# Three banks for the turned rows of the last chunks, one addition moved to VectorE, a state input dropped, and a power moved ahead of a bias addition

## The chip, the cores and the metric

The program runs on all 8 cores of one Trainium2 chip. Every core runs the same instructions and none talks to another. The time is the device time of the slowest core in microseconds (us).

TensorE (PE in the rows; PEld for its weight loads), VectorE (DVE), ScalarE (ACT), GpSimd (POOL) and SyncE (SP) each take their instructions in program order. They meet through semaphores, which the kernel increments and waits for by hand.

## The reference

The model has four layers over x of shape (16, 512, 128), each with a residual and a layer norm ahead of it: a graph attention, a Mamba-2 block, a graph ODE, and a mixture of eight experts. The change touches the end of the first and the second. What matters of the second, for each of 16 batches cut into 4 chunks of 128 rows:

```python
Y_diag = jnp.einsum('bcln,bcsn,bhcls,bcshp->bclhp', Cc, Bc, Lmat, xdt)
states = jnp.einsum('bcln,bhcl,bclhp->bchpn', Bc, decay_states, xdt)
# scan over chunks: each chunk sees the state that the chunks before it left (prevs)
Y_off = jnp.einsum('bcln,bchpn,bhcl->bclhp', Cc, prevs, jnp.exp(A_cum))
Y = (Y_diag + Y_off + xh * D[:, None]).reshape(Bsz, L, D_INNER)
Y = Y * jax.nn.silu(z)
Y = Y * jax.lax.rsqrt(jnp.mean(Y * Y, axis=-1, keepdims=True) + EPS) * norm_w
out = Y @ W_out
return out @ W_lin + b_lin
```

The state is carried from chunk to chunk inside a batch and starts from zero in the next, so the last chunk's own contribution to the state is read by nobody.

## The kernel before, in words

The program has five stages one after the other: setup, attention, scan (`mamba`), ODE, experts. Each stage is a block of its own, which all engines leave before the next begins. The first three stages are computed in full by every core.

**Scan.** There are Q = 64 chunks, q = 0 to 63. Chunk q belongs to batch b = q // 4 and is its chunk c = q % 4. Each engine has a loop over q, written out by hand, in which work of several chunks is interleaved. For one chunk:

- GpSimd, `scale(q)`: three products of the chunk's rows x: with the step size (L1168, tile `mb_xdt`), with the decay up to the chunk's end (L1169, `mb_xw`, which only the chunk's state product reads), and with D (L1170, `mb_xd`). Each increments `x_scaled` by one.
- TensorE, `outputs(q)`: the state product from `mb_xw` (L913, only where c < 3), the carried part from the state (L918, only where c > 0) and the part within the chunk (L922), into one of two banks `mb_b_y`.
- VectorE, `weigh(q)`: the 128x512 product of the decays and the scores (L1247), which `outputs(q)` reads. `decay(q)` and `state(q)` (L1255, L1270) carry the state on. `decay_off(q)` (L1276) scales the carried part into `mb_y_off`.
- GpSimd, `add_off(q)` (L1179): adds `mb_y_off` to `mb_xd`, for c > 0.
- VectorE, `sum_y(q)` (L1285): adds bank and `mb_xd` into `mb_y`.
- GpSimd, `gate(q)` (L1187): times silu(z). `rms(q)` (L1194): the power -1/2 of the sum of squares that ScalarE's `square(q)` (L1087) made.
- TensorE, `turn_y(q)` (L931): two transposes into the only bank `mb_b_yt`. ScalarE, `keep_y(q)` (L1078), copies them out. TensorE, `finish(q)` (L937), multiplies by the output weights into the same bank. VectorE, `finish(q)` (L1291), adds the result into X.

`turn_y(q)` waits for `x2` to reach q, which is VectorE's `finish(q - 1)`, since the bank is the same. In iteration q of the loops TensorE's order is `outputs(q)`, `finish(q - 3)`, the work that prepares later chunks, `turn_y(q - 2)`. VectorE's is `weigh(q + 1)`, `sum_y(q - 1)`, `decay(q)`, `decay_off(q)`, `state(q)`, `finish(q - 3)`, then the convolution's taps (L1235, into the two banks `mb_b_proj` and from them) of a later batch. GpSimd's is `add_off(q - 1)`, `scale(q + 1)`, `gate(q - 1)`, one `make_rstd` (L104, a 128x4 power for the next stage's norm) where c is 1, `rms(q - 2)`. After the loop GpSimd makes the power of batch 14, and the next stage makes that of batch 15.

From about chunk 58 on there are no taps and no projections left, so the two banks `mb_b_proj` lie idle.

**Attention.** The loops run over batches. At the end of each batch VectorE keeps the variances of the new X (`keep`), GpSimd raises them to -1/2 (`make_rstd`, L104), VectorE normalizes (`norm2`, L502), TensorE turns the result (`transposes2`, L593), ScalarE keeps it (L679), TensorE makes the step-size products (`step_products`, L599), and VectorE keeps those (`keep_dt`, L507). GpSimd's `add_bias(b)` (L405) adds the output bias to X after `norm2(b)` has read it. In the last iterations the order on GpSimd is: power of 14, `add_bias(14)`, power of 15, `add_bias(15)`. On TensorE it is: `step_products(13)`, `transposes2(14)`, `step_products(14)`, `transposes2(15)`, `step_products(15)`.

Of the kernel before, what the change touches and what calls it, by code (L numbers as in the profile page):

```python
# [22 lines left out]
P = 128  # L23
# [3 lines left out]
Q = B * T  # L27
# [303 lines left out]
def attention(nc, m, IN):  # L331
# [7 lines left out]
    with ExitStack() as stack:  # L339
# [38 lines left out]
        with nc.Block() as block:  # L378
# [6 lines left out]
            def _(pool):  # L385
# [23 lines left out]
                for b in range(B + 2):  # L409
                    if 2 <= b:  # L410
                        make_rstd(pool, m, S("stats1_kept"), b - 2).then_inc(S("rstd1"), 1)
                    if 1 <= b and b + 4 < B:
                        norm(b + 4)
                    if m.FIRST <= b + 5 < B:
                        x_rstd(b + 5)
                    if 2 <= b:
                        add_bias(b - 2)
# [313 lines left out]
def mamba(nc, m):  # L731
# [6 lines left out]
    with ExitStack() as stack:  # L738
# [62 lines left out]

        RAMP = 3

        def own_quarter(b):
# [6 lines left out]
        with nc.Block() as block:  # L811
# [39 lines left out]
            def _(pe):  # L851
# [53 lines left out]
                def outputs(q):  # L905
                    b, c = place(q)
                    bank = b_y[q % 2]
                    pe.wait_ge(S("x_scaled"), 3 * q + 2)
                    if c < T - 1:
# [16 lines left out]
                def turn_y(q):  # L926
                    pe.wait_ge(S("y_ready"), q + 1)
                    wait(pe, S("yt_ready"), q)
                    wait(pe, S("x2"), q)
                    for g in range(2):  # L930
                        mm = pe.transpose(b_yt[:, g * P:(g + 1) * P], YG[q % 2][:, g * P:(g + 1) * P], m.IDENT[:, :])  # L931
                    mm.then_inc(S("y_turned"), 1)

                def finish(q):
                    pe.wait_ge(S("yt_ready"), q + 1)
                    for g in range(2):
                        mm = pe.matmul(b_yt[:, 256:384], YT[q % 2][:, g, :], m.WF[:, g, :], start=(g == 0), stop=(g == 1))  # L937
                    mm.then_inc(S("out_product"), 1)
# [75 lines left out]
            def _(act):  # L1014
# [60 lines left out]
                def keep_y(q):  # L1075
                    act.wait_ge(S("y_turned"), q + 1)
                    wait(act, S("out_product"), q - 1)
                    act.activation(YT[q % 2][:, :, :], b_yt[:, 0:256].rearrange("p (g l) -> p g l", g=2), ACT.Copy)\  # L1078
                       .then_inc(S("yt_ready"), 1)
# [76 lines left out]
            def _(pool):  # L1156
                def scale(q):
# [5 lines left out]
                    if q >= 2:  # L1163
# [4 lines left out]
                    pool.tensor_tensor(heads(XDT[k][:, :]), xh, over_heads(m.DTS, q), ALU.mult).then_inc(S("x_scaled"), 1)  # L1168
                    pool.tensor_tensor(heads(XW[k][:, :]), xh, over_heads(m.DD, q), ALU.mult).then_inc(S("x_scaled"), 1)  # L1169
                    pool.tensor_tensor(heads(XD[q % 3][:, :]), xh, m.DH[:, :].unsqueeze(2).broadcast_to([P, HEADS, HD]),  # L1170
                                       ALU.mult).then_inc(S("x_scaled"), 1)

                def add_off(q):

                    if q % T == 0:
                        return
# [39 lines left out]
            def _(dve):  # L1216
# [55 lines left out]
                def decay_off(q):  # L1272
                    dve.wait_ge(S("outputs"), q + 1)
                    if q >= 2:
                        wait(dve, S("off_added"), states_before(q - 1))
                    dve.tensor_tensor(heads(YO[q % 2][:, :]), heads(b_y[q % 2][:, INNER:2 * INNER]), over_heads(m.EA, q),  # L1276
                                      ALU.mult).then_inc(S("off_decayed"), 1)

                def sum_y(q):
                    dve.wait_ge(S("outputs"), q + 1)  # L1280
# [6 lines left out]
                def finish(q):  # L1287
                    dve.wait_ge(S("out_product"), q + 1)
                    dve.wait_ge(S("rms_ready"), q + 1)
                    xq = m.X[:, q * P:(q + 1) * P]  # L1290
                    dve.scalar_tensor_tensor(out=xq, in0=b_yt[:, 256:384], scalar=RS[q % 2][:, 1:2], in1=xq, op0=ALU.mult,  # L1291
                                             op1=ALU.add).then_inc(S("x2"), 1)
# [51 lines left out]
                for q in range(Q + 3):  # L1344
# [10 lines left out]
                    if c < T - 1 and q < Q:  # L1355
                        state(q)
                    if c == 0 and q >= 3:
                        finish(q - 3)
# [802 lines left out]
```

## Time and profile before

| | us |
|---|---|
| median of 3 runs | 706.73 (703.93 to 708.09) |
| the profiled execution, its own time | 705.0 |
| its span, slowest core (core 6) | 703.3 |
| spans of the 8 cores | 693.0 to 703.3 |

Busy shares of the span on core 6: TensorE 88%, VectorE 77%, ScalarE 66%, GpSimd 58%. A row of the timeline gives the start in us from the span's start, the busy us, the engine, the line of the kernel, the operation, what it writes and reads with shapes, the number of instructions merged (x), and in brackets how long the engine sat idle ahead of it and what ended that. Ends of matmuls are modelled, and their weight loads overlap them.

### The profile page before, as it was taken

To read this page: it belongs to the slowest core of one execution; us is meant where nothing else is said; L and a number is where in the kernel's file an instruction comes from. 1 tells how busy PE (TensorE), PEld (TensorE's weight loads), DVE (VectorE), ACT (ScalarE), POOL (GpSimd) and SP (SyncE) were. 2 spreads that over 40 slices of the span, in tenths; PEclk is the share of its full clock that TensorE was granted. 3 is DMA by queue.
4 is the path that set the end of the run, shared out by engine and by line. 5 is a ranking of instruction groups with operands and counts; after the bars stand their busy time and mean duration, and the time that the engine had idled before them with its cause. 6 is when DMAs were issued, how large, how long until landed. Compare 5 with 4: busy or idle time off the path is not lost. (4 is left out here: it accounts for less than half of the span.)

```text
span 703.3 us, 13818 instructions; the slowest of 8 cores (693.0 to 703.3 us)
## 1 busy us (share of the span) xinstructions
PE 617.8 (88%) x3959; PEld 530.4 (75%) x3959; DVE 543.8 (77%) x1561; ACT 460.9 (66%) x944; POOL 408.2 (58%) x574
## 2 busy tenths in 40 slices
PE   3579999999976989999999999999987979987884
PEld 3368998989864778888888888888874567875562
DVE  5338979777757678999999999999964667724896
ACT  1188887878827678888888888888842223405572
POOL 3622554451331378888888998888895452401452
PEclk9989999999976699999999999999995989998898
DMA  7720000000000000000000000000000000000001
GB/s 193 188 73 1 1 1 2 1 1 1 1 1 24 5 9 11 11 11 10 11 12 10 11 12 10 12 11 11 9 1 0 1 0 2 1 0 1 1 1 30
DMA packets 21290, 12.24 MB, mean 17 GB/s; under 512 B 5048, under 2 KB 19360, under 8 KB 21216
## 3 DMA queue, kind: packets, MB, share of 16 engines
q1 hardware_dynamic: 19584, 11.10, 6.3%
q8 instruction: 33, 0.54, 0.3%
q10 hardware_dynamic: 1632, 0.27, 0.2%
q14 instruction: 41, 0.34, 0.2%
HBM read 8.47 MB, written 0.79 MB: 13 GB/s over the span
## 5 line engine op out<-in xcount | busy, mean ns | idle before, releaser
L1235 DVE SCALAR_TENSOR_TENSOR mb_conv<-mb_b_proj,conv_w,mb_conv 128x511 f32<-128x511 f32 (+1 forms) x141 | 104.2, 743 | 7.2 <-ACT mb_conv L1028 4.6
L581 PE MATMUL gat_b_o<-gat_wh,gat_probs_t 128*128 128x128 f32 x512 | 72.1, 285 | 4.8 <-ACT gat_probs_t L669 4.3
L922 PEld LDWEIGHTS mb_b_y<-mb_xdt,mb_seg_exp 128*128 128x128 f32 x512 | 68.8, 195 | 3.6
L1187 POOL TENSOR_TENSOR mb_y_gated<-mb_y,mb_z 128x256 f32<-128x256 f32 x64 | 51.7, 808 | 33.7 <-DVE mb_y L1285 32.7
L581 PEld LDWEIGHTS gat_b_o<-gat_wh,gat_probs_t 128*128 128x128 f32 x512 | 65.4, 200 | 6.2 <-ACT gat_probs_t L669 6.1
L922 PE MATMUL mb_b_y<-mb_xdt,mb_seg_exp 128*128 128x64 f32 x512 | 65.4, 272 | 0.0
L1247 DVE TENSOR_TENSOR mb_seg_exp<-mb_seg_exp,mb_xh 128x512 f32<-128x512 f32 x64 | 56.2, 879 | 5.9 <-ACT mb_seg_exp L1061 5.9
L1168 POOL TENSOR_TENSOR mb_xdt<-mb_xh,dt 128x256 f32<-128x256 f32 x64 | 40.6, 634 | 24.6 <-ACT mb_xh L1073 17.3
L1061 ACT ACTIVATE mb_seg_exp<-mb_b_seg 128x512 f32<-128x512 f32 x64 | 38.3, 598 | 18.4 <-PE mb_b_seg L887 17.5
L1170 POOL TENSOR_TENSOR mb_xd<-mb_xh,d_wide 128x256 f32<-128x256 f32 x64 | 48.0, 751 | 0.0
L654 ACT ACTIVATE gat_leaky<-gat_masked,gat_wh 128x512 f32<-128x512 f32 x64 | 45.5, 716 | 2.1
L1750 ACT ACTIVATE ode_z_turned<-ode_b_z 128x512 f32<-128x512 f32 x16 | 9.6, 597 | 56.1 <-PE ode_b_z L91 56.1
L937 PE MATMUL mb_b_yt<-mamba_w_out_lin,mb_yt 128*128 128x128 f32 x256 | 43.9, 296 | 2.6 <-ACT mb_yt L1078 2.6
L663 ACT ACTIVATE gat_probs<-gat_leaky,gat_exp_bias 128x512 f32<-128x512 f32 x64 | 45.5, 714 | 0.0
L1169 POOL TENSOR_TENSOR mb_xw<-mb_xh,dt_decay_out 128x256 f32<-128x256 f32 x64 | 45.3, 708 | 0.0
L1835 POOL TENSOR_TENSOR ex_hw<-ex_r,router_wide 128x512 f32<-128x512 f32 x16 | 24.8, 1551 | 35.2 <-ACT ex_r L1947 21.2
L432 DVE CUSTOM_DVE_ANT_0 gat_masked<-gat_b_s,neg_mask 128x512 f32<-128x512 f32 x64 | 40.2, 684 | 5.2 <-PE gat_b_s L559 5.2
L1078 ACT ACTIVATE mb_yt<-mb_b_yt 128x256 f32<-128x256 f32 x64 | 24.1, 376 | 27.9 <-PE mb_b_yt L931 27.9
L390 POOL TENSOR_TENSOR rstd<-rstd,minus_half 128x4 f32<-128x4 f32 x10 | 10.5, 1046 | 53.1 <-DVE rstd L476 53.1
L405 POOL TENSOR_TENSOR X<-X,b_lin_wide 128x512 f32<-128x512 f32 x16 | 20.3, 1270 | 35.1 <-DVE mamba_h L502 33.9
L937 PEld LDWEIGHTS mb_b_yt<-mamba_w_out_lin,mb_yt 128*128 128x128 f32 x256 | 36.4, 200 | 5.3 <-ACT mb_yt L1078 4.1
L1194 POOL TENSOR_TENSOR mb_rms<-mb_rms,minus_half 128x1 f32<-128x1 f32 x64 | 38.1, 595 | 3.8 <-ACT mb_square L1087 3.6
(333 smaller groups left out, 1988.4 us busy)
## 6 DMA issues: line engine op xcount, KB each, us to landing
X<-in_x SPq DMA_DIRECT2D x16, 256.0 KB, 6.3
mb_ct<-mb_xbc SPq DMA_DIRECT2D x16, 128.0 KB, 2.2
seg_rows_in<-cum_rows SPq DMA_DIRECT2D x128, 2.0 KB
adj<-in_adj SPq DMA_DIRECT2D x4, 256.0 KB, 4.8
w<-in_L_ffn_W SPq DMA_DIRECT2D x2, 512.0 KB
seg_rows_in<-cum_rows SPq DMA_DIRECT2D x64, 4.0 KB
w<-in_L_ffn_Wo SPq DMA_DIRECT2D x1, 512.0 KB
out<-ex_out SPq DMA_DIRECT2D x2, 256.0 KB, 2.4
```

Source lines behind the costliest of these rows:

```text
L432: dve.tensor_tensor_reduce(ZM[u][:, t, :], b_s2[:, :], m.NEGM[:, t, :], 1.0, 3 * NEG, ALU.add, ALU.max, TOP[u][:, t:t + 1]).then_inc(S("ma ...
L581: mm = pe.matmul(b_o[u][:, t * P:(t + 1) * P], PT[t % 2][:, s, :], WH[b % RING][:, s, 0:128], start=(s == 0), stop=(s == T - 1))
L654: act.activation(V[:, t, :], ZM[u][:, t, :], ACT.Prelu, bias=WH[b % RING][:, t, 128:129], alpha=LEAK)\
L663: act.activation(PS[u][:, t, :], V[:, t, :], ACT.Exp, bias=BIAS[u][:, 1, t:t + 1], accum_out=SUM[b % RING][:, t:t + 1]).then_inc(S("exped" ...
L922: mm = pe.matmul(bank[:, HD * h:HD * h + HD], ES[q % 4][:, h, :], XDT[q % 2][:, HD * h:HD * h + HD], start=True, stop=True)
L937: mm = pe.matmul(b_yt[:, 256:384], YT[q % 2][:, g, :], m.WF[:, g, :], start=(g == 0), stop=(g == 1))
L1168: pool.tensor_tensor(heads(XDT[k][:, :]), xh, over_heads(m.DTS, q), ALU.mult).then_inc(S("x_scaled"), 1)
L1169: pool.tensor_tensor(heads(XW[k][:, :]), xh, over_heads(m.DD, q), ALU.mult).then_inc(S("x_scaled"), 1)
L1170: pool.tensor_tensor(heads(XD[q % 3][:, :]), xh, m.DH[:, :].unsqueeze(2).broadcast_to([P, HEADS, HD]), ALU.mult).then_inc(S("x_scaled"), 1)
L1187: pool.tensor_tensor(YG[q % 2][:, 0:INNER], Y[q % 2][:, :], ZS[b % 2][:, c, :], ALU.mult).then_inc(S("y_ready"), 1)
L1235: op = dve.scalar_tensor_tensor(out=dst, in0=bank_of(b, k)[:, 0:N - back], scalar=m.CW[:, g, 3 - back:4 - back], in1=dst, op0=ALU.mult, op ...
L1247: dve.tensor_tensor(es, es, XH[q % 3][:, 320:448].unsqueeze(1).broadcast_to([P, HEADS, P]), ALU.mult).then_inc(S("m_ready"), 1)
```

## The change

With T = 4 and Q = 64, LATE is 58. It does four things.

1. Chunks 58 to 63 take the bank for `turn_y`, `keep_y` and both `finish` from three in turn: `mb_b_yt` and the two of `mb_b_proj`. Their `turn_y` waits for the last tap and the last gate input to be done, and for `x2` to reach q - 2 and no longer q.
2. For chunks 58, 59, 61, 62 and 63 the addition of the carried part moves from GpSimd to VectorE, behind `state(q)` in the same iteration and ahead of `finish(q - 3)`.
3. In every batch's last chunk (16 of 64) the product `mb_xw` isn't made. The semaphore counts are kept, and `outputs` there waits for one product fewer.
4. In attention, the power of batch 15 is issued right behind that of batch 14 and ahead of `add_bias(14)`.

```diff
                 for b in range(B + 2):
-                    if 2 <= b:
+                    if 2 <= b <= B:
                         make_rstd(pool, m, S("stats1_kept"), b - 2).then_inc(S("rstd1"), 1)
+                    if b == B:
+                        make_rstd(pool, m, S("stats1_kept"), b - 1).then_inc(S("rstd1"), 1)
...
+        LATE = Q - T - 2
+
+        def yt_bank(q):
+            return b_yt if q < LATE else (b_yt, *b_pj)[q % 3]
...
-                    pe.wait_ge(S("x_scaled"), 3 * q + 2)
+                    pe.wait_ge(S("x_scaled"), 3 * q + (2 if c < T - 1 else 1))
...
                 def turn_y(q):
                     pe.wait_ge(S("y_ready"), q + 1)
-                    wait(pe, S("yt_ready"), q)
-                    wait(pe, S("x2"), q)
+                    if q < LATE:
+                        wait(pe, S("yt_ready"), q)
+                        wait(pe, S("x2"), q)
+                    else:
+                        pe.wait_ge(S("conv_ready"), 3 * B)
+                        pe.wait_ge(S("z_ready"), 2 * B)
+                        pe.wait_ge(S("x2"), q - 2)
...
-                    pool.tensor_tensor(heads(XW[k][:, :]), xh, over_heads(m.DD, q), ALU.mult).then_inc(S("x_scaled"), 1)
+                    last = q % T == T - 1
+                    if not last:
+                        pool.tensor_tensor(heads(XW[k][:, :]), xh, over_heads(m.DD, q), ALU.mult).then_inc(S("x_scaled"), 1)
                     pool.tensor_tensor(heads(XD[q % 3][:, :]), xh, m.DH[:, :].unsqueeze(2).broadcast_to([P, HEADS, HD]),
-                                       ALU.mult).then_inc(S("x_scaled"), 1)
+                                       ALU.mult).then_inc(S("x_scaled"), 2 if last else 1)
 
                 def add_off(q):
 
-                    if q % T == 0:
+                    if q % T == 0 or q >= LATE:
                         return
...
+                def add_off(q):
+                    dve.wait_ge(S("off_decayed"), states_before(q))
+                    dve.wait_ge(S("x_scaled"), 3 * q + 3)
+                    dve.tensor_tensor(XD[q % 3][:, :], XD[q % 3][:, :], YO[q % 2][:, :], ALU.add).then_inc(S("off_added"), 1)
+
...
                     if c < T - 1 and q < Q:
                         state(q)
+                    if c and LATE <= q < Q:
+                        add_off(q)
                     if c == 0 and q >= 3:
                         finish(q - 3)
```

TensorE's and VectorE's `finish` and ScalarE's `keep_y` name `yt_bank(q)` where they named `b_yt`, and differ in nothing else.

## Rows read from the trace of the kernel before

**Rows 1.** Cores: span and mean granted clock of two of the eight.

```profile
core 3: 702.0 us, clock 0.946
...
core 6: 703.3 us, clock 0.938
```

**Rows 2.** Busy time by stretch, core 6: us, engines in turn, granted clock last but two.

```profile
250.00:505.00 255.00, 245.60 (x1713) 218.75 (x1713) 242.03 (x521) 217.57 (x452) 223.57 (x327) 1.00 0.04 10
505.00:541.00 36.00, 28.52 (x173) 24.47 (x171) 20.56 (x65) 14.86 (x43) 29.54 (x42) 0.82 0.02 5
```

**Rows 3.** Timeline, core 6, one steady iteration with c = 2.

```profile
398.40 0.68 DVE L1247 TENSOR_TENSOR mb_seg_exp<-mb_seg_exp,mb_xh 128x512 f32<-128x512 f32 x1
398.42 1.13 POOL L1169 TENSOR_TENSOR mb_xw<-mb_xh,dt_decay_out 128x256 f32<-128x256 f32 x1
...
400.74 0.22 ACT L1087 ACTIVATION_READ_ACCUMULATOR mb_square<-mb_y_gated 128x1 f32 x1
...
401.03 0.55 POOL L1194 TENSOR_TENSOR mb_rms<-mb_rms,minus_half 128x1 f32<-128x1 f32 x1
```

**Rows 4.** Group by line, whole span: count, busy us, mean ns, idle before.

```profile
L1179 POOL TENSOR_TENSOR mb_xd<-mb_xd,mb_y_off 128x256 f32<-128x256 f32 x48 | 35.6, 741 | 1.1 <-DVE mb_y_off L1276 1.1
```

**Rows 5.** Timeline, DVE, ahead of the loop: 128x256 from two SBUF tiles.

```profile
216.71 0.42 DVE L1317 TENSOR_TENSOR mb_seg_exp<-mb_seg_exp,mb_xd 128x256 f32<-128x256 f32 x1
```

**Rows 6.** Waits of DVE between 508 and 541 us, core 6.

```profile
DVE mb_y L1285 <- POOL mb_xd L1179: 4.6, 3, 2.0
...
DVE mb_y L1285 <- PE mb_b_y L922: 1.4, 1, 1.4
```

**Rows 7.** Timeline, DVE, end of the scan, core 6.

```profile
527.61 0.42 DVE L1270 TENSOR_TENSOR mb_state<-mb_state,mb_b_cs 64x256 f32<-64x256 f32 x1
528.07 0.35 DVE L1291 SCALAR_TENSOR_TENSOR X<-mb_b_yt,mb_rms,X 128x128 f32<-128x128 f32 x1
...
538.74 0.86 DVE L1301 BATCH_NORM_STATS2 mb_stats<-X 128x6 f32<-128x128 f32 x4
...
541.36 0.35 DVE L1291 SCALAR_TENSOR_TENSOR X<-mb_b_yt,mb_rms,X 128x128 f32<-128x128 f32 x1 [1.28 <-PE mb_b_yt L937]
```

**Rows 8.** Timeline, PE, end of the scan, core 6.

```profile
528.57 0.66 PE L931 MATMUL mb_b_yt<-ident,mb_y_gated 128*128 128x128 f32 x2 [2.28 <-DVE X L1291]
529.02 1.06 PE L918 MATMUL mb_b_y<-mb_state,mb_xbc 128*128 128x256 f32 x2
529.88 1.81 PE L922 MATMUL mb_b_y<-mb_xdt,mb_seg_exp 128*128 128x64 f32 x8
531.48 1.17 PE L937 MATMUL mb_b_yt<-mamba_w_out_lin,mb_yt 128*128 128x128 f32 x4
...
542.42 1.09 PE L1692 MATMUL ode_b_x<-X,own_rows_turned 128*64 128x512 f32 x1 [1.10 <-PEq L110]
```

**Rows 9.** Busy time by stretch, core 6, columns as in rows 2.

```profile
542.40:548.20 5.80, 5.78 (x10) 1.84 (x12) 5.63 (x15) 3.34 (x6) 1.98 (x3) 0.50 0.00 1
```

**Rows 10.** Timeline, PE, end of the scan, core 3.

```profile
530.97 0.60 PE L918 MATMUL mb_b_y<-mb_state,mb_xbc 128*128 128x256 f32 x2
531.40 1.00 PE L922 MATMUL mb_b_y<-mb_xdt,mb_seg_exp 128*128 128x64 f32 x8
...
541.40 1.94 PE L1692 MATMUL ode_b_x<-X,own_rows_turned 128*64 128x512 f32 x2 [1.10 <-PEq L110]
```

**Rows 11.** Timeline, POOL, end of the scan, core 6.

```profile
534.02 0.73 POOL L1187 TENSOR_TENSOR mb_y_gated<-mb_y,mb_z 128x256 f32<-128x256 f32 x1 [1.07 <-PE mb_b_yt L931]
...
535.25 1.02 POOL L104 TENSOR_TENSOR rstd<-rstd,minus_half 128x4 f32<-128x4 f32 x1
```

**Rows 12.** Timeline, end of the attention, core 6.

```profile
205.94 1.87 PE L599 MATMUL gat_b_turn<-mamba_in_w,mamba_HT 128*128 128x4 f32 x8 [0.69 <-ACT mamba_HT L679]
206.34 1.11 DVE L502 TENSOR_SCALAR gat_h<-X,mean_var,rstd 128x128 f32<-128x128 f32 x4 [2.27 <-POOL rstd L104]
...
207.67 1.09 PE L593 MATMUL gat_b_pt<-ident,gat_h 128*128 128x128 f32 x4
```

More of the change, by code:

```diff
@@ L927, in turn_y @@
                     pe.wait_ge(S("y_ready"), q + 1)
-                    wait(pe, S("yt_ready"), q)
-                    wait(pe, S("x2"), q)
+                    if q < LATE:
[5 more added lines that the diff above has]
+                        pe.wait_ge(S("x2"), q - 2)
                     for g in range(2):
-                        mm = pe.transpose(b_yt[:, g * P:(g + 1) * P], YG[q % 2][:, g * P:(g + 1) * P], m.IDENT[:, :])
+                        mm = pe.transpose(yt_bank(q)[:, g * P:(g + 1) * P], YG[q % 2][:, g * P:(g + 1) * P], m.IDENT[:, :])
                     mm.then_inc(S("y_turned"), 1)
@@ L936, in finish @@
                     for g in range(2):
-                        mm = pe.matmul(b_yt[:, 256:384], YT[q % 2][:, g, :], m.WF[:, g, :], start=(g == 0), stop=(g == 1))
+                        mm = pe.matmul(yt_bank(q)[:, 256:384], YT[q % 2][:, g, :], m.WF[:, g, :], start=(g == 0), stop=(g == 1))
                     mm.then_inc(S("out_product"), 1)
@@ L1077, in keep_y @@
                     wait(act, S("out_product"), q - 1)
-                    act.activation(YT[q % 2][:, :, :], b_yt[:, 0:256].rearrange("p (g l) -> p g l", g=2), ACT.Copy)\
+                    act.activation(YT[q % 2][:, :, :], yt_bank(q)[:, 0:256].rearrange("p (g l) -> p g l", g=2), ACT.Copy)\
                        .then_inc(S("yt_ready"), 1)
@@ L1290, in finish @@
                     xq = m.X[:, q * P:(q + 1) * P]
-                    dve.scalar_tensor_tensor(out=xq, in0=b_yt[:, 256:384], scalar=RS[q % 2][:, 1:2], in1=xq, op0=ALU.mult,
+                    dve.scalar_tensor_tensor(out=xq, in0=yt_bank(q)[:, 256:384], scalar=RS[q % 2][:, 1:2], in1=xq, op0=ALU.mult,
                                              op1=ALU.add).then_inc(S("x2"), 1)
```

## The prediction

> **What bounds the kernel now.** I read the view of the cores first: the time is that of the slowest, and cores 6 and 3 lie at 703.3 and 702.0 us [rows 1], so a gain that core 6 alone has is worth 1.3 us at most. The busy time by stretch comes next. In the scan's steady part, 250 to 505 us, TensorE is busy for 245.6 of 255 us and VectorE for 242.0, at clock 1.00; from 505 to 541 us they fall to 28.5 and 20.6 of 36 us, and GpSimd, with 29.5, is the busiest [rows 2]. So the end of the scan is a place where the engines wait for each other, and the waits tell for what. VectorE's `sum_y` waited three times, 4.6 us, for GpSimd's addition of the carried part, and once 1.4 us with TensorE named [rows 6]. TensorE had long made those outputs by then, so I put this one down to the same addition. TensorE's `turn_y(60)` waited 2.28 us for VectorE's `finish(59)`, the reader of the only bank, with `outputs(63)` queued behind it [rows 8].
>
> The granted clock was 1.00, 2.4 GHz, in the steady part, and 0.82 in the mean from 505 to 541 us [rows 2]: (1 - 0.82) / 0.5 x 36 = 13 us at the lower level, 1.2 GHz, so from about 528 us on, within that wait. The ODE stage's first 5.8 us still ran at 0.50 [rows 9]. On core 3 the same L922 group took 1.00 us where core 6 needed 1.81 [rows 8, 10], so the clock fell there only later.
>
> **Part 3, the dropped product: nothing.** It frees GpSimd of 16 instructions, one per batch, in the iteration with c = 2. There it took 1.13 us, part of which was waiting, since `weigh` on VectorE began 0.02 us earlier and ran 0.68 us [rows 3]. GpSimd next stops at `rms`, which starts at 401.03, just behind ScalarE's accumulator read of `square` (400.74 + 0.22) [rows 3]. ScalarE doesn't depend on the dropped product, so GpSimd starts `rms` at the same time and the rest of the batch is as before. The cover is this `rms` wait. `outputs` isn't held by the product either, since it is made one iteration ahead. Bounds over 15 batches: 0.1 us gained or lost in each when instructions shift against each other, 1.5 us either way. I take 0.
>
> **Part 4, the power ahead of the bias: nothing.** VectorE idled 2.27 us for the power of batch 15 before `norm2(15)` at 206.34 [rows 12], and this wait goes. But who is late next is TensorE: the eight products of `step_products(14)` take it from 205.94 to 207.8, and `transposes2(15)` follows at 207.67 (ends are modelled) with no idle time [rows 12]. The four slices of `norm2(15)` were ready from 206.34 + 0.28 on, all by 207.45. They come some 2 us earlier and wait in a buffer. `add_bias(14)` now runs behind the power, beside `norm2(15)`; even if it held that back by its whole length the slices would be in time. The moved step is one instruction, with no transfer, and no SyncE work is passed. At worst the power, now beside `norm2(14)`, blocks it for one slice, 0.28 us: bounds 0 to 0.3 us lost. I take 0.
>
> **Parts 1 and 2, the end of the scan.** I followed each queue from chunk 58.
>
> *Up to `state(62)`.* The four waits of `sum_y` go, 6.0 us [rows 6]. That of chunk 62, 1.3 of them, lies behind `state(62)`; 4.7 us lie ahead of it. Added there are three additions (58, 59, 61). VectorE did 128x256 from two SBUF tiles in 0.42 us [rows 5], with the semaphore 0.45, in place of GpSimd's 0.741 [rows 4]: 1.35 us. Queued behind each is `finish(q - 3)`, and the next `weigh`; TensorE's `turn_y(57)` and `outputs` wait for these. New waits appear: `decay_off(59)` and `finish(57)` now come before TensorE's products, and additions meet GpSimd's instructions. I put these at 1.15 us in all, by laying the rows out anew. Its bounds are 0.3 and 3.4 us, all of what is left. Net 2.2 us: `state(62)` ended at 528.03 [rows 7] and now ends near 525.8.
>
> *From there to `outputs(63)`.* It started at 529.02, 0.99 us behind `state(62)`, because `turn_y(60)` had waited for `finish(59)` at 528.07 to 528.42 [rows 7, 8]. With its own bank `turn_y(60)` is done before. Left is 0.15 us between engines, so 0.85 us are gained: `outputs(63)` starts near 525.95, 3.05 us earlier. The new waits for the last tap and the last gate input cost nothing: those belong to iterations 56 and 57, and the first late `turn_y` comes in iteration 60.
>
> *From `outputs(63)` to the ODE stage.* Now 529.02 to 542.42, 13.4 us on core 6 [rows 8], and 530.97 to 541.40, 10.4 us on core 3 [rows 10]; most of it is three rounds of `turn_y`, `keep_y` and the two `finish`. After the change these no longer follow each other through one bank, and the last chunk's own chain is left. At full clock: outputs 1.43 (530.97 to 532.40) [rows 10], `decay_off` and the addition 0.9 [rows 5], `finish(60)` 0.35 [rows 7], `sum_y` 0.42, `gate` 0.73 [rows 11], with 0.15 between engines: 4.0 us. Then GpSimd's `rms(62)` 0.55, `make_rstd(13)` 1.02, `rms(63)` 0.55 [rows 3, 11], VectorE's `finish(63)` 0.35: 6.5 us. What is late next is GpSimd's power of batch 14, 1.02 us: it needs the statistics that VectorE makes between `finish(62)` and `finish(63)` (from 538.74 on [rows 7]), so it ends about 0.7 us behind `finish(63)`. Then 0.7 us from the last instruction to the next stage (541.36 + 0.35 to 542.42 [rows 7, 8]). In all 7.9 us. At half clock TensorE is the bound again: outputs 2.67 (529.02 to 531.69), four `finish` at 1.17 and three `turn_y` at 0.66 [rows 8], three copies of 0.4 between them, as other 128x256 tiles take [rows 5], then 0.35 and 0.7: 11.6 us.
>
> **Collisions.** Where `weigh` and the product ran together, the product took 1.13 us [rows 3], of which some 0.5 was waiting: another GpSimd instruction of this size, the addition, takes 0.741 in the mean [rows 4]. If each of the five additions met such a partner they would cost 5 x 0.5 = 2.5 us, where the 1.15 us above hold about 1; the gain below would be 4.5 in place of 6.0 us. I keep this in the range. The Trainium skill, SBUF — State Buffer (under Reading the diagram), says that the port pair that VectorE and GpSimd share is an exclusive lock, which VectorE also takes with two SBUF inputs, and that the later instruction fully blocks. By that rule the moved additions can be held back where a sum from a bank could not, which speaks against this part of the change; the product's 1.13 us agrees with it.
>
> **The sum.** Core 3 at full clock: 3.05 + 10.4 - 7.9 = 5.6 us, so 696.4. Core 6, if its clock falls at the same place: 3.05 + 13.4 - 11.6 = 4.85, so 698.4; at full clock 8.55, so 694.8. The slowest of eight lies near 697.3, 6.0 us less. On the profiled run's own 705.0 us this is 699.0; the median of the runs is 1.7 us above that run, and the same gain gives **700.7 us**.
>
> **Rivals.**
>
> *The clock falls early on a late core.* If core 3 goes to half clock by `outputs(63)`, it gains 3.05 + 10.4 - 11.6 = 1.9 us, ends at 700.1 and is the slowest: 3.2 us less in all, 703.5. For it: core 6 fell in just this place. Against it: it fell in an idle time of 2.28 us, and such a wait is what goes. Chance 0.14.
>
> *The ODE stage starts at full clock.* Now its first 5.8 us run at half, TensorE busy throughout [rows 9]. If the clock no longer fell at the scan's end, 2.9 us more would go: 697.8. Against it: between the stages TensorE idles some 2 us, as long as in the wait in which the clock fell [rows 8]. Chance 0.10.
>
> *The attention wait was on the path.* Then 2 us more go: 698.7. TensorE's gapless row speaks against it. Chance 0.04.
>
> *Slower: the dropped product uncovers a collision in every batch.* `mb_xd` now starts where the product did and can hold `decay` back. VectorE has 13 us of idle time over 15 batches there [rows 2], 0.87 us each, to take such delays up. If three instructions of a batch were held back by 0.5 us each [rows 3], 15 x (1.5 - 0.87) = 9.5 us would come and 6.0 go: 710.2. It decides from 0.87 + 6.0 / 15 = 1.27 us per batch. Against it: GpSimd does less than before, and the time that it frees lies ahead of its `rms` wait. Chance 0.04.
>
> *The moves change nothing.* If `turn_y` was held not by the bank but by GpSimd's `gate`, the end of the scan keeps its pace: 706. The profile names VectorE's `finish` for that wait, 2.28 us [rows 8], so 0.08.
>
> **How the numbers follow.** The forecast has 0.60: 3.6 to 8 us gained, 698.5 to 703. The first rival takes the range up, with the collisions and the bound of 3.4 us; the second takes it down, with the first cores' 694.8 and 696.4: 697.0 to 705.0. About 0.5%, 3.5 us, is what a measurement of this kernel can tell from no change. Faster by more: 0.60 and 0.10 and 0.04 and a little of the first rival, 0.76. Within: 0.19. Slower: 0.05.
>
> **What would show it.** Right: no VectorE `sum_y` behind chunk 58 waits for GpSimd; `turn_y(58)` to `turn_y(63)` never wait for VectorE's `finish`; `outputs(63)` starts 0.2 us behind `state(62)`; from there to the ODE stage 8 us at full clock; the steady part as long as before; attention ends at the same time with `norm2(15)` 2 us earlier. Wrong: clock 0.50 from `outputs(63)` on most cores, additions of 0.9 us on VectorE, or a steady iteration longer than before.

## The result and the profile after

| | before | after |
|---|---|---|
| median of the runs | 706.03 us (703.44 to 708.09, 6 runs) | 697.08 us (695.66 to 698.83, 6 runs) |
| profiled run, its own time | 705.0 us | 697.41 us |
| its span, slowest core | 703.3 us (core 6) | 695.6 us (core 2) |

The ratio is 0.9892, with a 95% interval of 0.9863 to 0.992, which is 7.6 us of 706. The two medians lie 8.95 us apart; 6.0 us had been forecast. In some executions of a kernel the cores of one die ran at a lower clock and took some per cent longer, and these are left out of every ratio. Two further comparisons of the same kernel, told below, gave 0.991 (0.9877 to 0.9943) and 0.9926 (0.9906 to 0.9947).

The view of the cores after, which answers to [rows 1]:

```profile
core 2: 695.6 us, clock 0.947
...
core 5: 687.4 us, clock 0.958
core 6: 695.3 us, clock 0.955
```

Busy time by stretch, core 2 of the changed kernel (us; TensorE, its loads, VectorE, ScalarE, GpSimd; the granted clock is the last but two):

```profile
250.00:505.00 255.00, 245.63 (x1712) 218.75 (x1711) 240.66 (x519) 217.64 (x452) 215.09 (x313) 1.00 0.04 10
505.00:541.00 36.00, 30.32 (x195) 24.16 (x195) 28.31 (x84) 19.64 (x51) 28.82 (x40) 0.95 0.02 5
536.28:542.08 5.80, 5.80 (x16) 2.05 (x18) 5.66 (x15) 3.32 (x6) 1.95 (x3) 0.72 0.01 1
```

The steady part is as before, with 8.5 us less on GpSimd. At the end of the scan the clock is 0.95 in the mean where it was 0.82 [rows 2], and the ODE stage's first 5.8 us run at 0.72 where they ran at 0.50 [rows 9]. So it is on six cores (0.71 to 0.75); on cores 1 and 7 they still ran at 0.50.

VectorE's waits from 508 to 535 us, core 2, which answer to [rows 6]; L1289 is `decay_off`, L1309 `finish`:

```profile
DVE mb_y_off L1289 <- PE mb_b_y L928: 2.8, 4, 1.1
DVE X L1309 <- PE mb_b_proj L948: 1.4, 2, 1.1
DVE X L1309 <- PE mb_b_yt L948: 0.9, 1, 0.9
```

No `sum_y` waits for GpSimd any more. What is left are waits for TensorE, those of `decay_off` in chunks 58, 59, 61 and 63. The timeline of TensorE on the same core, in place of [rows 8] (L942 is `turn_y`, L924 and L928 `outputs`, L948 `finish`):

```profile
526.84 0.38 PE L942 MATMUL mb_b_yt<-ident,mb_y_gated 128*128 128x128 f32 x2
527.99 0.67 PE L924 MATMUL mb_b_y<-mb_state,mb_xbc 128*128 128x256 f32 x2 [0.77 <-DVE mb_state L1283]
528.50 1.00 PE L928 MATMUL mb_b_y<-mb_xdt,mb_seg_exp 128*128 128x64 f32 x8
...
533.50 0.71 PE L948 MATMUL mb_b_yt<-mamba_w_out_lin,mb_yt 128*128 128x128 f32 x4 [0.47 <-ACT mb_yt L1089]
536.28 6.20 PE L1712 MATMUL ode_b_x<-X,own_rows_turned 128*64 128x512 f32 x16 [2.07 <-PEq L110]
```

`turn_y(60)` at 526.84 waits for nothing, and the L928 group takes 1.00 us, so this is full clock. The last instructions of the scan on VectorE and GpSimd, in place of [rows 7, 11]:

```profile
527.42 0.42 DVE L1283 TENSOR_TENSOR mb_state<-mb_state,mb_b_cs 64x256 f32<-64x256 f32 x1
527.88 0.43 DVE L1295 TENSOR_TENSOR mb_xd<-mb_xd,mb_y_off 128x256 f32<-128x256 f32 x1
...
534.37 0.35 DVE L1309 SCALAR_TENSOR_TENSOR X<-mb_b_yt,mb_rms,X 128x128 f32<-128x128 f32 x1
534.54 1.01 POOL L104 TENSOR_TENSOR rstd<-rstd,minus_half 128x4 f32<-128x4 f32 x1 [0.68 <-DVE rstd L1325]
```

GpSimd's power of batch 14 is what ends last now, 0.8 us behind `finish(63)`.

**Lengths by stretch.** The three lengths below come from first rows of the timelines of all eight cores: from ScalarE's first row of the scan to `outputs(63)`; from there to the ODE stage's first product; from there to VectorE's first `own_x` row, which on core 2 after is this:

```profile
612.37 0.69 DVE L1607 TENSOR_TENSOR own_x<-ode_b_x,ode_const 128x512 f32<-128x512 f32 x1 [4.15 <-ACT ode_const L1794]
```

| us | scan up to `outputs(63)`, longest cores | `outputs(63)` to ODE | ODE to `own_x` | sum of these two |
|---|---|---|---|---|
| before | 316.5 to 316.8 (6 cores) | 10.42 to 10.69 (6 cores), 12.61, 13.40 | 77.5 to 78.3 | 88.1 to 91.7, mean 89.1 |
| after | 314.3 to 314.4 (5 cores) | 8.28 to 8.30 (all) | 75.9 to 78.4 | 84.2 to 86.6, mean 85.0 |

The other cores have scans 2.3 to 3.5 us shorter in both kernels; their clock in the scan's first 50 us is 0.84 to 0.88 in the mean, against 0.78 on the longest. So 2.3 us are gained up to `outputs(63)`, and 4.2 us in the mean between there and `own_x`, 6.5 us in all.

The slowest cores of the two traces, core 6 before and core 2 after, lie 7.7 us apart. Of this 2.5 us were gained up to `outputs(63)`, 5.1 in the tail (13.40 to 8.29 us) and 2.2 from the ODE stage to `own_x`; 2.1 were lost ahead of the scan and behind `own_x`, in code that is nearly or wholly the same. The 5.1 us are so many because core 6 of before had the longest tail of the eight. How often such a late core is the slowest is seen in the executions of before that were timed beside the experiments. The slowest core's clock is either 0.936 to 0.939 in the mean, as that of core 6 here (0.938), or 0.943 and more. In the four sets it is the low value in 1 of 24, 6 of 12, 0 of 10 and 8 of 11 executions. In the second and fourth set these took 706.9 us in the mean, the others 704.6 and 703.5. In the change no slowest core is under 0.947. So up to 2 or 3 us of a comparison with before hang on how often a late core came in that set, which is one reason why the ratios of the same change differ.

### The profile page after: what moved, and what is told of

Its sections match the earlier page's. It is cut to its first block and busy times, and to the rows that moved or that the text cites. A ratio compares the mean times of both kernels' runs of the same rounds, so it can differ in the third digit from the quotient of the medians.

```text
span 695.6 us, 13808 instructions; the slowest of 8 cores (687.4 to 695.6 us)
## 1 busy us (share of the span) xinstructions
PE 612.1 (88%) x3959; PEld 527.8 (76%) x3959; DVE 545.0 (78%) x1566; ACT 461.1 (66%) x944; POOL 396.9 (57%) x553
## 5 line engine op out<-in xcount | busy, mean ns | idle before, releaser
L1200 POOL TENSOR_TENSOR mb_y_gated<-mb_y,mb_z 128x256 f32<-128x256 f32 x64 | 53.3, 833 | 34.6 <-DVE mb_y L1303 34.6
L928 PEld LDWEIGHTS mb_b_y<-mb_xdt,mb_seg_exp 128*128 128x128 f32 x512 | 67.9, 193 | 3.4
L928 PE MATMUL mb_b_y<-mb_xdt,mb_seg_exp 128*128 128x64 f32 x512 | 64.6, 269 | 0.0
L1183 POOL TENSOR_TENSOR mb_xd<-mb_xh,d_wide 128x256 f32<-128x256 f32 x64 | 52.0, 813 | 0.0
L948 PE MATMUL mb_b_yt<-mamba_w_out_lin,mb_yt 128*128 128x128 f32 x240 | 39.2, 286 | 1.6 <-ACT mb_yt L1089 1.6
L398 POOL TENSOR_SCALAR gat_h<-X,minus_mean,rstd 128x128 f32<-128x128 f32 x64 | 27.7, 447 | 19.9 <-PE gat_b_turn L554 15.0
L1039 ACT ACTIVATE mb_conv<-mb_b_proj,conv_b,conv_w 128x512 f32<-128x512 f32 x47 | 36.5, 777 | 1.0 <-PE mb_b_proj L91 1.0
L454 DVE COPY gat_probs_t<-gat_b_pt 128x512 f32<-128x512 f32 x16 | 11.1, 692 | 33.1 <-PE gat_b_pt L574 33.1
```

The source lines that it names most:

```text
L928: mm = pe.matmul(bank[:, HD * h:HD * h + HD], ES[q % 4][:, h, :], XDT[q % 2][:, HD * h:HD * h + HD], start=True, stop=True)
L948: mm = pe.matmul(yt_bank(q)[:, 256:384], YT[q % 2][:, g, :], m.WF[:, g, :], start=(g == 0), stop=(g == 1))
L1200: pool.tensor_tensor(YG[q % 2][:, 0:INNER], Y[q % 2][:, :], ZS[b % 2][:, c, :], ALU.mult).then_inc(S("y_ready"), 1)
```

## The experiments

None of these kernels leaves anything of the computation out. A filler is a matmul into an idle bank whose result nobody reads. Ratios are to the kernel before, timed on the same chip. Each length is from one profiled execution. The last column is the sum of the two lengths above, mean of eight cores: 89.1 us before, 85.0 after.

| | kernel | ratio, 95% interval | `outputs(63)` to `own_x`, us |
|---|---|---|---|
| e1 | three banks alone | 1.0006 (0.9992 to 1.002) | 88.8 |
| e2 | addition on VectorE alone | 1.0045 (1.0021 to 1.0069) | 88.6 |
| e3 | dropped product and earlier power alone | 1.0013 (0.9996 to 1.003) | 88.9 |
| e4 | the change | 0.991 (0.9877 to 0.9943) | 84.4 |
| e5 | e1 with fillers in the wait for `state(62)` | 0.9919 (0.989 to 0.9947) | 86.6 |
| e6 | before, with fillers in the wait for `finish(59)` | 0.995 (0.9923 to 0.9976) | 87.6 |
| e7 | change, fillers at the scan's end | 0.985 (0.9821 to 0.9879) | 83.2 |
| e8 | change, two moves on VectorE | 0.9863 (0.9834 to 0.9892) | 82.9 |
| e9 | e8 with four fillers at the scan's end | 0.9907 (0.9881 to 0.9934) | 83.3 |
| e10 | e9, fillers in the ODE stage | 0.9872 (0.985 to 0.9893) | 80.7 |
| e11 | the change | 0.9926 (0.9906 to 0.9947) | 84.8 |
| e12 | e10, fillers in the experts stage | 0.9807 (0.9775 to 0.9839) | 80.5 |

e1 to e4 shared one chip and its runs of before, e5 to e8 a second, e9 to e11 the second again with new runs, e12 ran on a third. The change was timed beside e1 to e3 (as e4) and beside e9 and e10 (as e11), but not beside e5 to e8 and e12.

### The parts one by one (e1 to e4)

e1 keeps the diff's `yt_bank` and the waits of `turn_y`, and nothing else of it:

```diff
+        def yt_bank(q):
+            return b_yt if q < LATE else (b_yt, *b_pj)[q % 3]
```

> The three banks alone; all additions stay on GpSimd, the product for the last chunk is made, the power stays behind the bias. Theory (two separate queues at the scan's end, GpSimd's ahead of outputs(63) and the one bank's behind it): from the start of the scan to outputs(63) 1.0 us shorter than before (316.6 us on a core at full clock, so 315.6), since only turn_y(60)'s wait goes and VectorE still waits for GpSimd; from outputs(63) to the ODE stage 8.8 us in place of 10.4. In all 2.6 us at full clock. Rival (GpSimd bounds the whole end, the bank doesn't matter): under 0.5 us in all, the second stretch stays at 10 us or more.

e2 keeps VectorE's `add_off` alone:

```diff
-                    if q % T == 0:
+                    if q % T == 0 or q >= LATE:
...
+                    if c and LATE <= q < Q:
+                        add_off(q)
```

> The moved additions alone, with one bank. Theory: VectorE's sum_y waits for GpSimd go, 1.5 us less up to outputs(63) (315.1 us), of which turn_y(60)'s wait for finish(59) keeps back what the banks give; the stretch from outputs(63) to the ODE stage stays at 10.4 us at full clock, as its three rounds through one bank don't contain the addition. In all 1.5 us. Rival (the additions are the whole gain): 2.3 us or more up to outputs(63) and under 9 us behind it.

e3 keeps the dropped `mb_xw` and the earlier power alone:

> Parts 3 and 4 alone: the dropped product and the moved power. Theory: nothing; the steady iterations last as long as before, GpSimd waits for square's rms where the product was, 316.6 us up to outputs(63), 10.4 behind it, attention ends at the same time with norm2(15) 2 us earlier; time within 0.2% of before. Rival (they carry the rest of the 8.9 us that was measured over the 6.0 predicted): 2 to 3 us faster.

e4 is the whole change again:

> The change itself beside the three, on the same chip. Theory: 2.3 us less up to outputs(63) (314.3 us), 8.3 us behind it on every core since the clock is 1.00 through the end of the scan; e1 and e2 together give the same within 0.5 us (4.1 against 4.4 us); time 1.1% under before, of which 0.6% is this and the rest that the slowest core was one whose clock fell in the one-bank tail. Rival (the parts only work together): e1 and e2 sum to less than half of it.

The two parts that should have shared the gain have none of it alone. With the banks alone, TensorE on core 2, timeline of e1:

```profile
527.51 0.38 PE L940 MATMUL mb_b_yt<-ident,mb_y_gated 128*128 128x128 f32 x2
530.64 1.19 PE L922 MATMUL mb_b_y<-mb_state,mb_xbc 128*128 128x256 f32 x2 [2.75 <-DVE mb_state L1279]
531.62 1.81 PE L926 MATMUL mb_b_y<-mb_xdt,mb_seg_exp 128*128 128x64 f32 x8
```

and VectorE and GpSimd ahead of that:

```profile
527.44 0.72 POOL L1188 TENSOR_TENSOR mb_xd<-mb_xd,mb_y_off 128x256 f32<-128x256 f32 x1
528.36 0.42 DVE L1299 TENSOR_TENSOR mb_y<-mb_b_y,mb_xd 128x256 f32<-128x256 f32 x1 [2.28 <-POOL mb_xd L1188]
```

`turn_y(60)` is done at 527.51, but `outputs(63)` then waits 2.75 us for `state(62)`, which is queued on VectorE behind a `sum_y` that waits 2.28 us for GpSimd. With the addition alone the other wait is left, on core 2 of e2:

```profile
524.73 0.41 PE L935 MATMUL mb_b_yt<-ident,mb_y_gated 128*128 128x128 f32 x2 [1.93 <-DVE X L1300]
```

The scan's longest cores reach `outputs(63)` after 316.5 to 316.7 us in e1, 316.0 to 316.5 in e2 and 314.4 to 314.5 in e4. So the wait for the bank and the wait for the addition lie side by side ahead of `outputs(63)`: the later decides, and taking one away uncovers the other. My expectations of e1 and e2 had them one behind the other; the rival named for e4, that the parts work only together, came out. The second half is the clock: in e1 the L922 group of `outputs(63)` took 1.19 us on seven of eight cores, so there the clock fell in the 2.75 us wait. On core 3 it took 0.67 us and the next group 1.45, so there it fell about 1 us behind the wait. From `outputs(63)` to the ODE stage the seven cores took 11.46 to 11.47 us (core 3 10.63) where the change takes 8.28.

e2 is slower than before although its length from `outputs(63)` to `own_x` is not longer (88.6 us in the mean). On five of its cores the time from `own_x` to the end was 85.2 to 85.6 us where before has 80.9 to 82.6, in code that is the same; what drew the clock down there was not followed. In all nine executions of e2 that its ratio uses, the slowest core's clock is 0.936 to 0.939, a late core, where that was so in 1 of 24 of before on this chip. In e3 it was so in seven of nine. Its longest cores reach `outputs(63)` after 316.3 us, 0.2 to 0.5 us ahead of before; its tail is 10.6 to 13.4 us, and its time that of before: parts 3 and 4 give nothing that shows.

### Does the wait let the clock fall? (e5, e6)

e5 adds to e1, in iteration 62, ten fillers of 128x512 behind `turn_y(60)`; e6 adds to the kernel before eight of them ahead of it:

```diff
+                    if q == Q - 2:
+                        fill(10)
```

> The three banks alone, as in the run before, and ten matmuls that nothing needs (128x512, into the idle bank of the decay sums) behind turn_y(60), where TensorE had waited 2.75 us for state(62). Theory A, the clock falls because of that wait: with TensorE busy there the granted clock stays 1.00 up to the next stage, outputs(63) starts as late as without the filler (316.6 us from the start of the scan), and from there to the ODE stage it is 8.3 to 9.0 us instead of 11.46: the time falls by some 2.5 us, ratio 0.996. Theory B, the clock falls for what the other engines do (GpSimd and VectorE both loaded): it falls all the same, 11.4 us stay.

> The kernel before with eight such matmuls ahead of turn_y(60), into an idle bank, so that TensorE is busy in its wait of 1.9 to 2.3 us for finish(59). Theory A: no core has its clock fall ahead of outputs(63); from outputs(63) to the ODE stage all eight cores take 10.4 us as core 3 did, and none 12.6 or 13.4; the slowest core and with it the median gain 0 to 3 us, nothing is gained up to outputs(63). Theory B: the late cores stay at 12.6 to 13.4 us.

TensorE on core 2 of e5, with the same e1 schedule around the fillers:

```profile
522.54 2.54 PE L933 MATMUL mb_b_seg<-below_r,ident_r 128*128 128x512 f32 x10
525.55 0.67 PE L922 MATMUL mb_b_y<-mb_state,mb_xbc 128*128 128x256 f32 x2 [0.47 <-DVE mb_state L1287]
526.06 1.00 PE L926 MATMUL mb_b_y<-mb_xdt,mb_seg_exp 128*128 128x64 f32 x8
```

`outputs(63)` comes as late as in e1, but TensorE is busy for most of the wait, and the groups behind it run at full clock. On all eight cores the tail is 9.39 to 9.41 us, 2.07 less than in e1 and somewhat above the 8.3 to 9.0 expected. The longest scans are 316.5 us, as without fillers. Theory A holds and B falls: nothing else was changed. By its time e5 (0.9919) can't be told from the change (0.991), though by the lengths it gains less. Part of this is that before had a late core as its slowest in six of twelve executions on that chip, and e5 in none of four; the rest isn't explained. On core 6 of e6 the row of the chunk product is

```profile
525.11 2.09 PE L930 MATMUL mb_b_proj<-below_r,ident_r 128*128 128x512 f32 x8
...
528.32 1.00 PE L922 MATMUL mb_b_y<-mb_xdt,mb_seg_exp 128*128 128x64 f32 x8
```

where core 6 of before took 1.81 us [rows 8]. No core has a tail of 12.6 or 13.4 us any more; they take 9.9 to 10.9. This agrees with the late core's extra 3 us of before being this fall. In none of the seven executions of e6 is the slowest core's clock under 0.943, where it was 0.936 to 0.939 in six of twelve of before on that chip.

The Trainium skill, TensorE: Matmul & The Clock Gate (HAM oscillation), tells of a kernel in which every group of matmuls starts at the lower clock because a wait stands ahead of it. These rows agree: behind the 2.75 us wait the two groups took 1.19 and 1.81 us, with fillers in it 0.67 and 1.00. In e1 this cost as much as the banks had won.

### The stage boundary (e7, e8)

e7 adds to the change six fillers behind TensorE's `finish(63)`. e8 moves two steps on VectorE, the addition of chunk 58 and the statistics of batch 14:

```diff
-                    if c and LATE <= q < Q:
+                    if c and LATE <= q < Q and q != LATE:
                         add_off(q)
...
                     if c and q >= 3:
                         finish(q - 3)
+                    if q == LATE:
+                        add_off(q)
+                    if q == Q:
+                        stats(B - 2)
...
-                        if b >= 2:
+                        if 2 <= b < B:
                             stats(b - 2)
```

> The whole change, and six matmuls that nothing needs behind TensorE's finish(63), so that TensorE idles about 0.7 us instead of 2.07 between the stages. If it is this idle time that lets the clock fall for the ODE stage's first 3.4 us, the fall goes or comes later and 0 to 1.7 us are gained, while outputs(63) to the ODE stage stays at 8.3 us. If the change of stage itself lets it fall, the first 3.4 us stay at 0.50 and nothing is gained.

> The whole change with two moves more on VectorE: add_off(58) behind finish(55) instead of ahead of it, and the statistics of batch 14 right behind finish(59..) in iteration 64 instead of between finish(62) and finish(63), so that GpSimd's power of batch 14 needn't be the last. Up to outputs(63): 0.2 to 0.35 us less than the change's 314.35, since turn_y(56) no longer waits 0.16 us for finish(55). From outputs(63) to the ODE stage: 7.5 to 7.7 us instead of 8.29, with VectorE's finish(63) last. Together about 1 us, ratio to the kernel before 0.9 points of a per cent or so below that of the change at most 0.2: 0.989 to 0.990. If the power isn't what holds the stage, 8.29 stays.

e7, core 6, timeline of TensorE and the stretch behind it:

```profile
531.89 1.63 PE L936 MATMUL mb_b_x<-below_r,ident_r 128*128 128x512 f32 x6
534.21 8.94 PE L1720 MATMUL ode_b_x<-X,own_rows_turned 128*64 128x512 f32 x32 [0.69 <-PEq L110]
```

```profile
534.21:540.01 5.80, 5.80 (x24) 2.29 (x26) 5.75 (x15) 3.32 (x6) 1.95 (x3) 1.00 0.01 1
```

The fall at the ODE stage's start is gone on all eight cores, and it is the idle time between the stages that had let it come. ODE to `own_x` takes 74.5 to 75.5 us where the change has 75.9 to 78.4. One fall is left in this part, some 25 us later behind a wait of 4.05 us; every core of every kernel up to e9 has it.

e8, core 3, timeline of VectorE and GpSimd:

```profile
511.19 1.11 DVE L1260 TENSOR_TENSOR mb_seg_exp<-mb_seg_exp,mb_xh 128x512 f32<-128x512 f32 x1
...
513.30 0.73 POOL L1200 TENSOR_TENSOR mb_y_gated<-mb_y,mb_z 128x256 f32<-128x256 f32 x1
513.37 0.95 DVE L1295 TENSOR_TENSOR mb_xd<-mb_xd,mb_y_off 128x256 f32<-128x256 f32 x1
...
531.66 1.02 POOL L104 TENSOR_TENSOR rstd<-rstd,minus_half 128x4 f32<-128x4 f32 x1
```

The tail is 7.56 to 7.58 us on all cores, 0.72 less, as expected: the power of batch 14 starts 0.43 us ahead of `finish(63)` (532.09) and no longer waits for anything. It still ends last, by 0.24 us, which the expectation had otherwise. TensorE's idle time between the stages is 1.35 us there instead of 2.07, and on four of eight cores the clock no longer fell in it (74.5 us to `own_x`). Up to `outputs(63)` nothing was gained (314.3 to 314.7 on the longest cores), and the rows show where the 0.3 us went. `add_off(59)` now starts 0.07 us behind GpSimd's `gate` and takes 0.95 us, where in the change it took 0.49; `weigh` takes 1.11 where it took 0.88. The Trainium skill, SBUF — State Buffer (Reading the diagram), says that when a VectorE instruction with two SBUF inputs meets a GpSimd instruction that reads SBUF, whichever starts first keeps the shared port pair for its whole length and the other is blocked. The numbers agree roughly: 513.30 + 0.73 is 514.03, and the addition ended at 514.32, 0.29 us behind that, where alone it takes 0.42 [rows 5].

### Putting them together (e9 to e12)

e9 is e8 with four fillers behind `finish(63)`. e10 adds fourteen in the ODE stage:

```diff
                     z(b, u)
+                    if b == 3:
+                        for k in range(14):
+                            pe.matmul(b_z0[0][:, :], RTS.high[:, 0, 0:2, :], RTS.high[:, 0, :, :],
+                                      start=True, stop=True)
                     chain(b)
```

> The two moves on VectorE together with four filler matmuls (128x512) behind TensorE's finish(63). From outputs(63) to the ODE stage 7.57 us on all cores, as the moves alone gave, and the ODE stage starts at full clock and takes 74.5 us to the first use of its own rows instead of 76.1. If the two gains add: some 2.3 us less than the change, about 694.9 us, ratio 0.984. If what the fillers keep is lost again in the later fall at 555 us, only the 0.7 us of the moves stay: 0.989.

> The same, and fourteen fillers more in the ODE stage, behind the fourth batch's products, where TensorE waits 4.05 us for a power of the matrix and the clock fell on all cores once it had not fallen before. If that wait is what lets it fall, the later half-clock stretch at 555 to 560 us goes: some 1 us less on most cores. If not, nothing is gained, or up to 0.5 us lost where the fillers stand in the way of the chain's product.

> The change once more, unchanged, on the chip and in the rounds of the two runs before, for the difference between them: ratio 0.989 to 0.991, from outputs(63) to the ODE stage 8.28 us.

e9's interval overlaps with e11's, so its gain over the change isn't shown by the times. Nor is that of e7 or e8, whose intervals overlap with that of the change's first comparison; what they gain is read from the lengths alone. e11 itself came out at 0.9926, somewhat above the 0.989 to 0.991 expected. The tail of e9 was 7.83 us and not 7.57: four fillers end last, one too many. ODE to `own_x` was 75.4 to 75.7 us on seven cores, not 74.5, with a longer half-clock stretch behind the 4.04 us wait. Core 5 of e9, timeline and stretch:

```profile
557.68 0.80 PE L1683 MATMUL ode_b_chain<-ode_R_powers 128*128 128x128 f32 x2 [4.04 <-DVE ode_R_powers L1567]
```

```profile
555.00:565.00 10.00, 7.32 (x26) 6.07 (x27) 5.54 (x13) 1.75 (x3) 3.39 (x4) 0.66 0.00 0
```

The same core in e10:

```profile
555.46 3.33 PE L1753 MATMUL ode_b_z<-ode_rt_high 128*128 128x512 f32 x14
559.73 0.49 PE L1683 MATMUL ode_b_chain<-ode_R_powers 128*128 128x128 f32 x2 [0.93 <-DVE ode_R_powers L1567]
```

```profile
505.00:580.00 75.00, 69.57 (x367) 53.14 (x367) 56.66 (x185) 30.21 (x71) 46.99 (x57) 1.00 0.01 3
```

No half-clock stretch is left up to `own_x`, which comes 72.89 to 72.94 us behind the ODE stage's start on all eight cores, some 3 us less than on most cores of the change. e10's interval lies wholly below e11's. But from `own_x` to the end its cores took 80.1 to 87.9 us, and on core 2 the stretch there reads

```profile
612.00:641.00 29.00, 24.78 (x74) 18.21 (x75) 14.78 (x35) 11.00 (x19) 5.94 (x4) 0.54 0.00 0
```

so the clock fell at the experts stage's start, around a TensorE wait of 3.39 us that ended at 613.08 on this core. e12 fills that one too, with three fillers instead of four at the scan's end. The four fillers in the experts stage are in full float32, and each is two instructions in the rows:

```diff
+                busy(3)
                 turn_h(0)
+                busy(1)
                 layer1(0)
```

> The change with the two moves, three fillers behind TensorE's finish(63) (one fewer than before, since four ended last), fourteen in the ODE stage's 4.05 us wait, and in the experts stage three matmuls of 128x512 (full float32) in TensorE's 3.38 us wait for own_h and one in its 1.50 us wait behind the turning. Theory A, every half-clock stretch here hangs on a TensorE wait right ahead of it: from outputs(63) to the ODE stage 7.6 us, from there to the first use of its own rows 72.9, and from there to the end 80.1 us on all cores, where 80.1 to 87.9 were seen; the ratio falls from 0.9872 to 0.982 or so, about 691 us. Theory B, these falls are drawn by what the chip did before, and come at the next idle time whatever is filled: the span's last part stays at 80 to 88 us.

Core 4 of e12, timeline of TensorE and a later stretch:

```profile
620.26 2.81 PE L1936 MATMUL ex_b_y_turned<-w,ident 128*128 128x512 f32 x6 [1.49 <-PEq L110]
622.91 0.60 PE L1912 MATMUL ex_b_y<-ident,own_h 128*128 128x128 f32 x4
```

```profile
636.00:645.00 9.00, 7.22 (x15) 4.46 (x16) 8.05 (x9) 3.25 (x6) 4.31 (x3) 0.64 0.00 1
```

The tail is 7.60 us and ODE to `own_x` 72.9 on all cores, as expected. The fall at the experts stage's start is gone. One some 15 us later remains (on this core TensorE had idled 2.50 us up to 637.78), and others behind 660 us, so that the last part took 79.9 to 83.4 us and not 80.1 everywhere. Its mean is 81.6 us, against 83.5 in e10 but 81.9 in before. The median was 693.14 us against 706.51 of before on that chip, ratio 0.9807. This is the lowest ratio here, though e12 shares no chip with the others; its interval (up to 0.9839) lies below the change's three (0.9863 at the lowest) and below e10's, and overlaps with those of e7 and e8. On its chip before had a late core as its slowest in 8 of 11 executions, so the ratio flatters e12 by up to 2.4 us (706.0 in the mean against 703.5 without them). It was not tried which later wait lets the remaining falls come.

## Why the prediction was right, and where its steps missed

The sign came out, and the gain within a factor of 1.5; the time lay 3.6 us below the forecast, 0.1 us inside the range's lower edge. Step by step:

- **What bounds.** Right. The waits for the addition and for the one bank held the end of the scan, and both are gone.
- **Parts 3 and 4 at zero.** Right, by e3, and by the rows of after. In a steady iteration of core 2:

```profile
399.84 1.13 POOL L1183 TENSOR_TENSOR mb_xd<-mb_xh,d_wide 128x256 f32<-128x256 f32 x1
...
402.45 0.55 POOL L1207 TENSOR_TENSOR mb_rms<-mb_rms,minus_half 128x1 f32<-128x1 f32 x1 [0.58 <-ACT mb_square L1098]
```

  `mb_xd` took over the dropped product's place and its 1.13 us [rows 3], and `rms` waits longer: 9.8 us over the span in place of 3.8. At the end of attention:

```profile
205.60 2.07 DVE L504 TENSOR_SCALAR gat_h<-X,mean_var,rstd 128x128 f32<-128x128 f32 x4
...
207.42 1.87 PE L601 MATMUL gat_b_turn<-mamba_in_w,mamba_HT 128*128 128x4 f32 x8 [0.69 <-ACT mamba_HT L681]
...
209.15 1.09 PE L595 MATMUL gat_b_pt<-ident,gat_h 128*128 128x128 f32 x4
```

  `norm2(15)` now comes right behind the power, 2.2 us earlier against `step_products(14)`, is stretched from 1.11 to 2.07 us by `add_bias(14)` beside it [rows 12], and is still over before TensorE gets to it, gapless.
- **Up to `outputs(63)`: 3.05 us forecast, 2.3 measured.** `outputs(63)` does start 0.15 us behind `state(62)` (527.42 + 0.42 to 527.99). The term that was mis-sized is the 2.2 us up to `state(62)`, 1.6 measured when the two traces are laid on each other at chunk 57. TensorE is the new bound there: ahead of `state(62)`, `decay_off` waits 0.48, 0.73 and 1.06 us for it, 2.3 in all where it was 1.1 before, and `finish(57)` another 0.91. `add_off(58)` ahead of `finish(55)` costs `turn_y(56)` 0.2 us. My 1.15 us for new waits and collisions should have been 1.8, and the shares were off further: about 1 us of it was for collisions, which took under 0.3.
- **The tail at full clock: 7.9 us forecast, 8.29 measured**, with the power of batch 14 last, as the working had it, 0.8 us behind `finish(63)`.
- **The late core at half clock, 11.6 us: this didn't happen.** I left core 6 at half clock in its tail and took core 3 as having had full clock. But core 3's tail of before also ran at 0.78 in the mean: its clock fell some 6 us behind `outputs(63)`. After the change TensorE does all its work in the tail at full clock on all eight cores, and the clock falls only in the idle time behind it (0.94 to 1.00 in the mean up to the ODE stage). e5 shows that a wait just ahead of `outputs(63)` lets the clock fall; for the later fall inside the tail, whose waits went too, this is argued and not tested.
- **The ODE stage unchanged: wrong.** I had two cases, half clock for 5.8 us as before, or full clock. On six cores it came in between: the clock falls in the 2.07 us of idle time between the stages and is back after (1 - 0.72) / 0.5 x 5.8 = 3.2 us. On cores 1 and 7 half clock held through the 5.8 us, and they gained nothing here (78.3 and 78.4 us to `own_x`). Half of the 2.6 us that the six save is 1.3. From the ODE stage to `own_x` the longest cores went from 78.0 to 78.3 us down to 75.9 to 76.1, so this is where the gain that was not forecast lies; the tail of an undisturbed core gave 2.1 us where 2.5 were forecast. The rest of it, under 1 us, is a shorter stretch behind the 4.05 us wait, and whether that follows from the change stays open: in e3 five cores had 75.9 to 76.0 us to `own_x` too, though with longer tails. Full clock there was the second rival, and e7 reaches it with six fillers.
- **The sum.** 2.3 + 4.2 is 6.5 us, near the 6.0 forecast, but by luck in part, since it comes by other terms: 0.75 less ahead of `outputs(63)`, 0.4 less in an undisturbed tail, and the rest from an ODE stage that I had taken as unchanged. The ratios of the three comparisons give 5.2, 6.3 and 7.6 us of 706.
- **The rivals.** No late core fell early, attention was off the path, and no collision in every batch came: the steady part has 245.63 us of TensorE in 255, as before. (That stretch holds 55 chunks, not quite 14 batches and not the 15 of that rival, so VectorE's idle time was 0.94 us per batch and not 0.87.) Collisions exist: of the five additions on core 2 four took 0.42 to 0.49 us and one 0.60, against 0.95 in e8. The price of 0.5 us was right, and the order happened to avoid it.

## What to carry to other kernels

Two waits that end at the same instruction can lie side by side; before pricing a change by parts, ask for each which wait is there if it alone goes. A short TensorE wait can cost its own length and then the half clock behind it, so that removing it can be worth more than the wait, and filling it with useless matmuls can be worth something without removing it. Each fall that is prevented can uncover the next one, so compare whole stretches of all cores, not one row.

## What was not expected of the hardware

- In e1 a wait of 2.75 us was followed by half clock at once on seven of eight cores, and about 1 us later on the eighth; in e2 one of 1.91 to 1.93 us was followed by it in `turn_y(60)` on two of eight (0.66 us where the others took 0.41).
- Behind one wait of 4.05 us all eight cores fell in before, the change, e7, e8 and e9; fourteen fillers that left 0.93 us of it ended this on all eight (e10).
- In parts of the program that no kernel here changes (`own_x` to the end, up to e10), the time is 80 to 88 us, longest where the granted clock is at half for longest, a spread as large as the whole gain of the change.
